# Cross attention with layer norm on one core: transposing attention rows to columns in three and one, ahead of the spreads

## The diff under test

The four transposes of `attn_to_columns` for batch b - 2, which opened the even step behind the scores, are gone from the loop. `columns_ahead` does three of them ahead of the even step's `spread_max` and one ahead of the odd one's, into columns of Bk beside the spread. VectorE (`take_columns`), behind `score_bias`, copies them to attnT; before, ScalarE did (`take_attn`). `check_den` stands between the maximum and the bias of the next even step; before, it closed the odd step. Waits follow. The last two batches transpose as before. Left out of the diff: the line that declares the two new semaphores, s_cols and s_colsc.

```diff
@@ -338,6 +338,9 @@
             return (a[:, 0:1024].rearrange("p (h s) -> p h s", h=GH)[:, :, 0:P],
                     a[:, 1024:FIRST].rearrange("p (k g h s) -> p k g h s", k=2, g=2, h=2),
                     a[:, FIRST:SW].rearrange("p (h s) -> p h s", h=GH)[:, :, 0:P])
+
+        COLUMN_PARTS = (((0, 0), (0, 1), (1, 0)), ((1, 1),))
+        COLUMN_RANGE = ((0, 3 * P), (3 * P, 4 * P))
 
         block = ctx.enter_context(nc.Block())
 
@@ -604,6 +607,7 @@
                 last.then_inc(s_t, 1)
 
             def attn_to_columns(b, bank):
+                pe.wait_ge(s_colsc, 2 * (L - 2))
                 pe.wait_ge(s_attn, (b + 1) * T)
                 for c in range(C):
                     for i in range(T):
@@ -611,10 +615,20 @@
                                                    attn[:, i, c * P:(c + 1) * P], ident[:, :])
                 last.then_inc(s_aT, 1)
 
+            def columns_ahead(b, j, m):
+
+                pe.wait_ge(s_oa, m)
+                pe.wait_ge(s_attn, (b + 1) * T)
+                for slot, (c, i) in enumerate(COLUMN_PARTS[j]):
+                    last = nc.tensor.transpose(Bk[:, (slot + 1) * P:(slot + 2) * P], attn[:, i, c * P:(c + 1) * P], ident[:, :])
+                last.then_inc(s_cols, 1)
+
             def out_project(b, bank):
-                pe.wait_ge(s_aTc, b + 1)
+                pe.wait_ge(s_colsc, 2 * b + 1)
                 for i in range(T):
                     for c in range(C):
+                        if i == T - 1 and c == C - 1:
+                            pe.wait_ge(s_colsc, 2 * b + 2)
                         last = nc.tensor.matmul(bank[:, i * E:(i + 1) * E], attnT[:, c, i * P:(i + 1) * P], wo[:, c, :],
                                                 start=(c == 0), stop=(c == C - 1))
                     last.then_inc(s_y, 1)
@@ -665,9 +679,6 @@
                     pe.wait_ge(s_v, 1)
                     project_q(1, Bk)
                     continue
-
-                if j == 0 and has(b - 2):
-                    attn_to_columns(b - 2, Bk)
 
                 if j == 0 and b < L:
                     if m == 2:
@@ -688,7 +699,7 @@
                 if m == 1:
                     pe.wait_ge(s_q, 2)
                 elif j == 0:
-                    after(pe, s_aTc, b - 1)
+                    after(pe, s_attn, (b - 1) * T)
                     pe.wait_ge(s_bias, m)
                     if m == 2:
                         pe.wait_ge(s_ob, 1)
@@ -706,6 +717,8 @@
                 pv_early(2 * m - 1, late_o(m))
                 pv_late(2 * m - 1, late_o(m))
                 if m != 1 and m != 3:
+                    if has(b - 2):
+                        columns_ahead(b - 2, j, m)
                     spread_max(m)
                     pe.wait_ge(s_ob, m)
                 else:
@@ -724,6 +737,8 @@
                     if has(b - 1):
                         pe.wait_ge(s_ob, m)
                         pe.wait_ge(s_bias, m + 1)
+                        if has(b - 2):
+                            pe.wait_ge(s_colsc, 2 * (b - 2) + j + 1)
                         o_to_rows(b - 1, j, Bk)
             m = M - 2
             scores(m)
@@ -733,7 +748,7 @@
             pe.wait_ge(s_tri, 3 * m)
             pv_early(2 * m - 2, O_ps[0])
             pv_late(2 * m - 2, O_ps[0])
-            pe.wait_ge(s_aTc, L - 1)
+            pe.wait_ge(s_aTc, 1)
             pv_early(2 * m - 1, O_ps[1])
             pv_late(2 * m - 1, O_ps[1])
             pe.wait_ge(s_ob, m)
@@ -754,7 +769,7 @@
             pe.wait_ge(s_tri, 3 * m)
             pv_early(2 * m - 2, O_ps[0])
             pv_late(2 * m - 2, O_ps[0])
-            pe.wait_ge(s_aTc, L)
+            pe.wait_ge(s_aTc, 2)
             pv_early(2 * m - 1, O_ps[1])
             pv_late(2 * m - 1, O_ps[1])
             pe.wait_ge(s_oa, m)
@@ -850,8 +865,8 @@
                 nc.scalar.copy(o_sb[b % 2][:, g, :], src).then_inc(done, 1)
 
             def take_attn(b, bank):
-                act.wait_ge(s_aT, b + 1)
-                after(act, s_y, b * T)
+                act.wait_ge(s_aT, b - (L - 3))
+                act.wait_ge(s_y, b * T)
                 nc.scalar.copy(attnT[:, :, :], halves(bank)).then_inc(s_aTc, 1)
 
             def normalise(b):
@@ -882,8 +897,6 @@
                     continue
                 if b == L:
                     take_attn(L - 2 + j, A)
-                elif j == 0 and has(b - 2):
-                    take_attn(b - 2, Bk)
                 if j == 1 and b < L and has(b - 3):
                     normalise(b - 3)
                 if b < L:
@@ -987,7 +1000,7 @@
                 nc.vector.reciprocal(rden[:, :, heads], den_c[:, :, heads]).then_inc(s_last_den, 1)
                 dve.wait_ge(s_last_den, 2 * k + 2)
                 if k == 0:
-                    dve.wait_ge(s_aT, L)
+                    dve.wait_ge(s_aT, 2)
                 nc.vector.tensor_tensor(attn[:, :, k * P:(k + 1) * P].rearrange("p t (h d) -> p t h d", d=DH), rows[:, :, :, 0:DH],
                                         rden[:, :, heads].unsqueeze(3).broadcast_to([P, T, HC, DH]),
                                         ALU.mult).then_inc(s_last_attn, 1)
@@ -999,6 +1012,13 @@
                 nc.vector.tensor_scalar(var_e[p][:, :], agg[p][:, :, 1], EPS, None, ALU.add).then_inc(s_var_dve, 1)
                 nc.vector.tensor_scalar(nmean[p][:, :], agg[p][:, :, 0], -1.0, None, ALU.mult).then_inc(s_var_dve, 1)
 
+            def take_columns(b, j):
+
+                lo, hi = COLUMN_RANGE[j]
+                dve.wait_ge(s_cols, 2 * b + j + 1)
+                after(dve, s_y, b * T)
+                nc.vector.tensor_copy(attnT[:, :, :].rearrange("p c s -> p (c s)")[:, lo:hi], Bk[:, P:P + hi - lo]).then_inc(s_colsc, 1)
+
             def take_den(b, i):
                 dve.wait_ge(s_t, b * T + i + 1)
                 if i == 0:
@@ -1009,7 +1029,10 @@
                 dve.wait_ge(s_den, b * T + i + 1)
                 nc.vector.reciprocal(rden[:, i, :], den_c[:, i, :]).then_inc(s_rden, 1)
                 dve.wait_ge(s_rden, b * T + i + 1)
-                after(dve, s_aT, b)
+                if b == L - 1:
+                    dve.wait_ge(s_aT, 1)
+                elif b > 0:
+                    dve.wait_ge(s_cols, 2 * b - 1 + i)
                 nc.vector.tensor_tensor(attn[:, i, :].rearrange("p (h d) -> p h d", d=DH), o_rows(b, i)[:, :, 0:DH],
                                         rden[:, i, :].unsqueeze(2).broadcast_to([P, HEADS, DH]),
                                         ALU.mult).then_inc(s_attn, 1)
@@ -1062,7 +1085,11 @@
                 score_max(m)
                 if j == 0 and has(b - 3):
                     aggregate(b - 3)
+                if j == 0 and has(b - 2):
+                    check_den(b - 2)
                 score_bias(m)
+                if has(b - 2):
+                    take_columns(b - 2, j)
                 if m == 1 or m == 3:
                     dve.wait_ge(s_pv, 2 * m)
                     nc.vector.tensor_copy(o_sb[(2 * m - 1) // G % 2][:, (2 * m - 1) % G, :], late_o(m)).then_inc(s_ob, 1)
@@ -1080,8 +1107,6 @@
                 if has(b - 1):
                     take_den(b - 1, j)
                     divide(b - 1, j)
-                    if j == 1 and m < M - 3:
-                        check_den(b - 1)
 
             m = M - 2
             score_max(m)
```

More of the change, by code:

```diff
@@ L307, in cross_attention_layer_norm_kernel @@
             "s_s", "s_max", "s_zero", "s_tr", "s_bias", "s_exp", "s_tri", "s_pv", "s_o")
-        s_t, s_den, s_rden, s_attn, s_okd, s_aT, s_aTc = sems("s_t", "s_den", "s_rden", "s_attn", "s_okd", "s_aT", "s_aTc")
+        s_t, s_den, s_rden, s_attn, s_okd, s_aT, s_aTc, s_cols, s_colsc = sems("s_t", "s_den", "s_rden", "s_attn", "s_okd", "s_aT", "s_aTc", "s_cols", "s_colsc")
         s_xbo, s_y, s_yx, s_st, s_agg, s_var, s_rstd, s_shift, s_z0, s_z1, s_z = sems(
```

## What the kernel has to compute

```python
qh, kh, vh = heads(q @ Wq.T), heads(k @ Wk.T), heads(v @ Wv.T)
scores = jnp.einsum('bhqd,bhkd->bhqk', qh, kh) / math.sqrt(dh)
scores = jnp.where(mask_pad == 0, NEG, scores)
scores = jnp.tril(scores)
scores = jnp.where(scores == 0, NEG, scores)
attw = jax.nn.softmax(scores, axis=-1)
out = jnp.einsum('bhqk,bhkd->bhqd', attw, vh)
out = out.transpose(0, 2, 1, 3).reshape(B, S, E)
out = out @ Wo.T + bo
return layer_norm(out + res, gamma, beta)
```

## Baseline

| | us |
|---|---|
| median of 3 runs | 159.17 |
| lowest, highest | 158.23, 159.50 |
| the profiled execution's own time | 158.71 |
| its span in the trace | 157.2 |

### Its profile

How to read it: one execution, slowest core, us unless ns; L and a number is a source line. 1 busy time by engine, 2 the same in 40 slices (tenths; PEclk the granted TensorE clock), 3 DMA queues, 4 the chain that set the end, 5 groups by cost and what they waited for, 6 DMA issues and landing times.

```text
span 157.2 us, 3329 instructions
## 1 busy us (share of the span) xinstructions
PE 144.4 (92%) x1249; PEld 95.4 (61%) x1249; DVE 122.4 (78%) x196; ACT 91.3 (58%) x123; POOL 86.1 (55%) x131
## 2 busy tenths in 40 slices
PE   7898999999999999999999999999999988889970
PEld 7676666666656566666666565666665646466430
DVE  6258777777985899678985898688967898998982
ACT  3217573766459373868279555958287746568420
POOL 5000509050815044873856674873577487895983
PEclk9999999999999999999999999999999999999998
DMA  5699000500042002401050005101010100010013
GB/s 161 183 285 253 25 0 0 178 26 0 0 144 62 0 2 65 139 0 67 6 200 4 32 34 156 44 4 67 20 48 4 67 4 0 0 69 0 4 67 136
DMA packets 8528, 10.05 MB, mean 64 GB/s; under 512 B 696, under 2 KB 6208, under 8 KB 8512
## 3 DMA queue, kind: packets, MB, share of 16 engines
q1 hardware_dynamic: 7968, 9.58, 19.3%
q10 hardware_dynamic: 544, 0.26, 0.6%
HBM read 7.74 MB, written 2.10 MB: 63 GB/s over the span
## 4 chain that ended last, share of the span: by engine, by line
PE 67%; DVE 18%; ACT 5%; POOL 4%; issue 3%; DVEq 0%; ACTq 0%; POOLq 0%
PE m_ps L516 18%; PE m_ps L590 9%; PE m_ps L534 9%; PE s_ps L544 7%; PE m_ps L618 6%; PE s_ps L550 4%; PE m_ps L597 4%; ACT o_sb L850 3%; DVE s_copy L940 3%; DVE y L1033 3%; DVE stats L1038 3%; PE m_ps L610 2%; PE s_ps L642 2%; DVE s_copy L949 2%; PE m_ps L603 2%
## 5 line engine op out<-in xcount | busy, mean ns | idle before, releaser
L399 POOL TENSOR_SCALAR_AFFINE_SELECT prob<-prob 128x512 f32<-128x512 f32 (+1 forms) x48 | 37.4, 806 | 52.3 <-ACT prob L843 52.3
L843 ACT ACTIVATE prob<-s_ps,bias 128x2048 f32<-128x2048 f32 (+1 forms) x32 | 47.6, 1537 | 5.5 <-DVE bias L955 5.5
L949 DVE TENSOR_SCALAR_CACHE_REDUCE s_copy<-s_ps 128x3072 bf16<-128x3072 f32 x13 | 43.6, 3352 | 7.5 <-PE s_ps L544 7.5
L544 PE MATMUL s_ps<-qz,kT_b 32*128 32x256 f32 (+1 forms) x192 | 31.8, 485 | 0.7 <-DVE kT_b L1058 0.6
L960 DVE TENSOR_TENSOR all_nonzero<-s_copy,all_nonzero 128x3072 bf16<-128x3072 bf16 x14 | 24.5, 1748 | 0.0
L550 PE MATMUL s_ps<-qz,kT_b 32*128 32x256 f32 x128 | 22.5, 426 | 0.1
L544 PEld LDWEIGHTS s_ps<-qz,kT_b 32*128 32x128 f32 x192 | 15.1, 183 | 11.7 <-ACT prob L843 7.7
L590 PE MATMUL m_ps<-prob,v 128*32 128x256 f32 x240 | 19.2, 391 | 0.0
L516 PE MATMUL m_ps<-xT_b,wq 128*128 128x256 f32 x64 | 16.8, 405 | 1.8 <-ACT o_sb L850 1.4
L534 PE MATMUL m_ps<-wv,cT_b 128*128 128x256 f32 x64 | 15.8, 390 | 0.0
L516 PE MATMUL m_ps<-cT_b,wk 128*128 128x256 f32 x64 | 15.6, 384 | 0.0
(11 more groups left out here) (115 smaller groups left out, 202.9 us busy)
## 6 DMA issues: line engine op xcount, KB each, us to landing
xT_b<-in_xT_dram SPq DMA_DIRECT2D x8, 256.0 KB, 3.1
cT_b<-in_cT_dram SPq DMA_DIRECT2D x8, 256.0 KB, 3.6
x_b<-in_x_dram SPq DMA_DIRECT2D x8, 256.0 KB, 3.1
out_dram<-z SPq DMA_DIRECT2D x6, 256.0 KB, 2.2
wv<-in_WvT_dram SPq DMA_DIRECT2D x1, 256.0 KB, 3.2
wo<-in_WoT_dram SPq DMA_DIRECT2D x1, 256.0 KB, 4.7
out_dram<-y SPq DMA_DIRECT2D x2, 128.0 KB, 1.7
out_dram<-z SPq DMA_DIRECT2D x2, 128.0 KB, 1.8
```

The costliest lines, as they stand in the source:

```text
L399: pool.affine_select(out=diag, in_=diag, compare_op=ALU.is_ge, fill=0.0, base=0, pattern=[[0, n] for n in free] + [[1, P]], channel_multip ...
L544: return nc.tensor.matmul(s_ps[:, EARLY_BANK[strip], at:at + (heads.stop - heads.start) * S], kT_b[p][rows, j, 0:P], qz[p][rows, j, heads, ...
L843: nc.scalar.activation(prob[m % 2][:, part], s_ps[:, :, :].rearrange("p a n -> p (a n)")[:, part], ACT.Exp, bias=bias[m % 2][:, :], scale= ...
L949: nc.vector.tensor_scalar(s_copy[m % 2][:, :], flat, SCALE, None, ALU.mult, ALU.max, accum_out=gmax_p[m % 2][:, :]).then_inc(s_max, 1)
```

## Measured

The edit saved 0.67% of the run time.

| | before | after |
|---|---|---|
| median of 20 runs, us | 158.88 | 157.53 |
| lowest, highest | 157.94, 159.58 | 157.09, 158.57 |
| ratio, 95% interval | | 0.9933 (0.9916 to 0.9951) |
| profiled execution's own time, us | 158.71 | 157.14 |
| its span in the trace, us | 157.2 | 155.7 |

What follows compares the result with a forecast made beforehand. No engine is full; the chain of scores, maximum, spread, bias and exp bounds the loop. Gains of 0.17 less 0.03, about 0.15 us a pair over five pairs, give 0.8 us: 158.4 us, range 157.0 to 159.7.

Steps and rivals of the forecast that it cites:

- The even step's attention products end 0.49 us sooner: Even step, TensorE: without four transposes project_k starts 0.59 us sooner but runs 1.99 us, not 1.89; attention products end 0.49 sooner.
- Three transposes cost 0.37 us, at 0.12 each: Even step, TensorE ahead of the spread: three transposes come back at 0.49 / 4 = 0.12 us each, 0.37 us together.
- The maximum allows the spread to move: Even step: the spread moves from 97.53 to about 97.4, gaining 0.12 us; the maximum, ready at 97.07, allows that.
- The den check no longer stands ahead of the maximum: perhaps 0.05 us: VectorE, ahead of the even step's maximum: with the den check gone from there, perhaps 0.05 us more gain.
- The odd step's transpose costs 0 to 0.1 us: Odd step, ahead of the spread: TensorE is ready about when the maximum allows, so one 0.12 us transpose costs 0 to 0.1.
- Copies on VectorE are off the chain: VectorE, behind the bias: copies moved from ScalarE take about 0.45 and 0.2 us, where it has room before o's rows.
- The strong case for slower: Transposes cost 0.16 us each, the odd one delaying its spread fully: chain up to 0.2 us longer a pair, 160.2 us.

## Looking back

### Why the prediction was right, and which of its terms were not

The change took the four transposes of attention rows off the head of the even step, where TensorE had waited with them for VectorE's attention rows, and put three ahead of the even step's spread of the maximum and one ahead of the odd one's; the copies went from ScalarE to VectorE. The prediction was 158.4 us, 0.8 us below the 159.17 measured until then, with 157.0 to 159.7 as its range. Measured were 157.53 us against 158.88 in 20 runs each, a ratio of 0.9933 (0.9916 to 0.9951), so 1.07 us. In the traces the loop with the change took 85.19 us instead of 86.05, 0.86 us less. Direction and size held, the size in part by luck: a gain that did not come stood in for gains that were put too small or not seen, and the first and the last pair of steps gained less than the others. The time itself lies 0.87 us under the forecast; 0.29 of that is the kernel before, whose median was 158.88 in the 20 runs and not 159.17.

The main cause is that TensorE no longer waits for VectorE's attention rows at the head of the even step. In the changed kernel it goes on to its next projection, project_k, 4.09 us behind the start of the odd step's exponentials; in the kernel before, with the last weight load of the scores at 3.57 in both, it stood until 4.25 for these rows. By these 0.16 us all its later work, the spread included, came later. The transposes themselves held it 0.39 us there, and the three that come back ahead of the even step's spread cost 0.33. So the even step's bias comes 0.22 us sooner. In a step where the rows had long been ready (step 4) it gained 0.07, and in steps 6, 8, 10 and 12, with waits of 0.11, 0.14, 0.16 and 0.15 us, it gained 0.18, 0.20, 0.22 and 0.20. These waits are read from the traces; no run removed them alone. What the runs show is that TensorE's order between the scores and the even spread sets the time of a pair of steps: with the three transposes done twice a pair grew from 17.01 to 17.34 us, and the kernel took 1.0066 of the time before instead of 0.9933; with them left out, so that part of the attention isn't computed, the pair fell to 16.81 us.

Term by term:

- *The even step's attention products end 0.49 us sooner.* Measured 0.65 - 0.10 = 0.55 us. Right mechanism, a little small: the wait for the attention rows, put at about 0.1 us from no row, was 0.16.
- *Three transposes cost 0.37 us, at 0.12 each.* Measured 0.33, or 0.11 each, both from the change and from doing them twice. The 0.12 was the time from the first transpose to project_k's first matmul divided by four, and so held a quarter of the 0.10 us by which project_k's first matmul follows its load; by the loads it is 0.39 / 4 = 0.10. The Trainium skill, page "TensorE: Matmul & The Clock Gate", section "Part 4: PE-mode transpose", gives about 275 ns for one 128x128 bf16 transpose in a kernel. The trace has 0.27 us (f32) as one record's duration too, but that isn't what one more costs in a row of them: 0.11 us.
- *The maximum allows the spread to move.* It did: it was complete at 95.83 us and the spread's load came at 96.09. With the three transposes left out the load came 0.11 us behind the maximum, and 0.18 us of the 0.33 was gained, so only that much room was left.
- *The den check no longer stands ahead of the maximum: perhaps 0.05 us.* This step failed. The maximum did start 0.08 us sooner, but the even spread does not wait for the maximum, it waits for TensorE. With the check put back in the changed kernel the pair took 17.00 us instead of 17.01; with the check moved alone in the kernel before, the loop took 86.04 us instead of 86.05. The prediction had said that only what moves the spread or the start of the maximum counts; where the spread waits for TensorE, a sooner maximum moves nothing.
- *The odd step's transpose costs 0 to 0.1 us.* 0.03 was put into the sum. It was 0.06: leaving it out took 0.07 us off the pair. The maximum is complete there at 87.39 us, the transpose's load comes at 87.46 and the spread's at 87.52, so little of it could hide.
- *Copies on VectorE are off the chain.* They took 0.55 and 0.28 us, not 0.45 and 0.2. No run took them off VectorE. In the trace they lie in time in which it had waited: before, 0.71 us for o's rows in the even step (at 83.33), after, none (81.83), and the odd maximum still waits 1.27 us for TensorE. One, in step 13 (122.17), is drawn in the chain, but the stretch from that step's exponentials to the next maximum did not grow (4.37 and 4.38 us). ScalarE's relief brought nothing that shows: with a copy of 128x512 put on it again at the same place the pair took 17.02 us.
- *Not foreseen:* from the even step's exponentials to the odd maximum it took 4.20 us instead of 4.27. Before, TensorE stood idle behind the even spread until ScalarE had copied o, and project_q started 0.20 us behind the bias (98.09 and 97.89); the three transposes fill that time, and it starts 0.13 ahead of it (96.37 and 96.50). So TensorE comes to o's rows 1.38 us behind the exponentials' start instead of 1.71, and starts the first part of the scores at 2.12 instead of 2.24 (81.94 - 79.82 and 83.23 - 80.99 in the timelines, step 8), when the first part of the exponentials is done. The second part starts 3.03 us behind them in both; the weight loads in it that before waited for the first part's scores come at 3.35 instead of 3.49. In both kernels with the transposes at the old place the stretch is 4.27 or 4.28 us, in all with them moved or left out 4.20 to 4.22. That this is what makes the 0.07 was read from the traces, and no run tried it by itself. It cancels the odd step's cost.

In a pair, then, -0.22 + 0.06 - 0.07 = -0.23 us where about 0.15 was forecast (0.17 less 0.03 is 0.14). Without the 0.05 for the den check that did not come, the forecast was 0.09: the even step was 0.10 short, the odd step's cost 0.03 short, and the 0.07 was missing. Over five pairs the mean is 0.17 us, as the first and last of them gained less (0.14 and 0.13 us). In the first, step 4 had no wait for the attention rows to lose. In the last, step 14's maximum ends the count, and it did not start sooner behind step 13's exponentials (4.37 and 4.38 us), where the other even maxima, with the den check gone from ahead of them, start 0.07 to 0.09 us sooner.

The strong case for slower, transposes of 0.16 us each with nothing gained in the even step, fell with the 0.11 us that one costs.

TensorE's busy time says none of this. It was 16.7 us of a pair before and after (17.22 and 17.01 us). The Trainium skill, page "Perfetto Trace Analysis", section "Identifying the Most-Contended Engine", holds matmul busy time for a poor measure of how close a kernel is to its peak, as pipelined instructions look smaller in the trace. These traces agree that it tells little: 92% in both kernels, with the loop 1% shorter. The reason given there no run here shows.

### What to carry to other kernels

Work taken off the head of an engine's step and put back later in the same step gains its wait, not its own length: here the wait was 0.16 us, and the transposes' own 0.39 us came back, 0.33 in the even step and 0.06 in the odd one. Put back where the engine would have waited for something else, it can gain a little more: 0.07 us here, read from the traces. Before a gain is counted on an operand that comes sooner, ask which of the two ends last where they meet, the operand or the engine that is to use it; only that one counts, and in one step it may be the one, in the next the other. A small change is best judged in the trace over the stretch that holds it: 0.86 us stood clear there, where the pairs in the middle of one trace repeat to 0.04 us or better, while the start alone differed by up to 1.25 us.

### What the runs showed of the hardware

- A transpose of 128x128 f32 in a row of them costs TensorE 0.11 us, though each has a record of 0.27 us: three more in the even step moved the bias by 0.33 us.
- A projection that follows the scores directly has its first matmul and its first weight load at the same time and runs 1.99 us; one that follows four transposes has its first load 0.10 us ahead of its first matmul (94.07, 94.17) and runs 1.89. From the load to the last attention products it is 3.13 us in both, so the start of the first matmul showed 0.10 us more than was gained.
- The time from a finished maximum to the load of its spread on TensorE was 0.11 to 0.12 us wherever TensorE had to wait for it (96.17 to 96.28 with the three transposes left out, 88.63 to 88.75 in the odd step before).
